# Causal attention in one core: the row maxima from paired three-piece products, exponentials 22 steps behind, three score banks

## The chip, the cores and the metric

One NeuronCore of a Trainium2 chip runs the whole program. The metric is the device time of one execution in microseconds.

## The reference, cut to what matters

The program computes a two-layer network on 2 sequences of 2048 tokens, D = 256. The change touches one stage of it, the causal attention of the second layer, 16 heads of width 16:

```python
        q = proj(wq, bq)
        k = proj(wk, bk)
        v = proj(wv, bv)
        scale = 1.0 / np.sqrt(HD).astype(np.float32)
        scores = jnp.einsum('bhqd,bhkd->bhqk', q, k) * scale
        mask = jnp.triu(jnp.full((t, t), NEG, jnp.float32), k=1)
        attn = jax.nn.softmax(scores + mask, axis=-1)
        out = jnp.einsum('bhqk,bhkd->bhqd', attn, v)
        out = out.transpose(0, 2, 1, 3).reshape(b, t, d)
        return out @ wo + bo
```

The stage delivers `out` before its last transposition and `wo`, in fp32, for the stage behind it.

## The kernel before

`phase_qkv` computes q, k and v in chunks of 512 tokens. It splits q and k into three bf16 pieces each, whose sum is the fp32 value (`piece`), and stores them to a DRAM tensor `qk_pieces` (L1007). `phase_attention` (L1129) then works on 8 groups of 4 heads (`GH`): index i runs over 4 blocks of 128 channels, `a` over the two halves of a block. Tiles Q, K and Vg hold two groups, `a` = 0 and 1.

A group has 4 chunks of 512 queries, taken from c = 3 down to 0. A chunk has steps n = 0 .. 4(c+1)-1, so a group has 16+12+8+4 = 40 steps. In each step two different things are done, for two different groups:

- Row maxima (`maxima`, L1218 to L1231) of the group `mxg`: for each of the four heads a product with 128 queries stationary and 512 keys streaming, over 96 rows: six products of pieces (`PAIRS`) stacked. The first four steps of a chunk are on the diagonal: they have 128, 256, 384 and 512 columns and a second product of 128 columns that adds the mask. VectorE reduces each head's bank (L1332). There are three such banks (`MX`).
- Exponentials of the group `eg`, one group behind: transposed scores (`scores_t`, L1192 to L1201), keys stationary and queries streaming, over 99 rows: the 96 and three rows that carry the pieces of the negated maximum. The last four steps of a chunk are diagonal (512, 384, 256, 128 columns, with a mask product). ScalarE takes the exponential of two heads at once, 1024 columns (L1315), from one of two pairs of banks (`ST`), and `pv` (L1204 to L1214) multiplies it, in fp32, by v. The four heads' products in `pv` use four column strips of the array and accumulate in one bank (`OV`); each is recorded as two instructions.

TensorE's order in a step is S M S M S M S M PV (S = scores, M = maxima), and PV is that of the step before. At a chunk's end VectorE makes three bf16 pieces of the negated maxima in six small operations spread over the next reductions (`piece_step`, L1335 to L1351). TensorE turns them (`turn_max`), VectorE copies them (`row`), SyncE sends them by DMA into rows 96 to 98 of Q. `act_out` copies OV, `turn_out` turns it, `out` divides and writes the result over v. There is one group of maxima alone at the start, seven of both, and one of exponentials alone at the end. SyncE's queue also reloads Q and K of a chunk when `qk_free` says that it is done.

## Time and profile before

| | |
|---|---|
| Time, median of 3 executions | 3268.66 us (3267.9 to 3269.92) |
| Profiled execution: span, first to last instruction | 3267.9 us |
| Profiled execution: own time | 3267.9 us (the lowest of the three) |
| TensorE busy with matmuls | 2563.5 us (78%) |
| VectorE busy | 1938.9 us (59%) |
| ScalarE busy | 1305.9 us (40%) |
| GpSimd busy | 48.7 us (1%) |
| Attention, first product to last result | 1231.6 to 2227.1 us |

TensorE is busiest over the span, but the span is made of many stages. Only the attention and the stores before it are touched; the rows that stand below the change show who waits inside it. Matmuls are pipelined: a recorded duration includes the way through the array, so that the distance of two starts, not the duration, is what one costs in a stream. In the rows, PEq, ACTq and DVEq are the sequencers of the engines, and "[0.96 <-ACTq L1314]" means 0.96 us idle until the wait on line 1314 was over.

### The profile page before, as it was taken

Reading aid. Unit: us, or ns where it says so; the run is one execution under the profiler, and the core shown is the slowest. Engines: PE = TensorE matmul, PEld = TensorE weight load, DVE = VectorE, ACT = ScalarE, POOL = GpSimd, SP = SyncE. Lnnn points to the kernel's source line nnn. Section 1 sums busy time; section 2 is a strip of 40 time slices with the busy share of each in tenths; the row PEclk is TensorE's granted clock in tenths of the full one; section 3 lists DMA queues with packets and bytes.
Section 4 is the critical chain, followed back from the end, with each engine's and each line's share of the span. In section 5 each row is a group of like instructions: output and inputs, shape, how many; then the busy total and the mean of one; then the engine's idle time right before and its main releaser. Section 6 shows DMA issues by size and latency. Waiting matters only on the chain. (4 is left out here: it accounts for less than half of the span.)

```text
span 3267.9 us, 42926 instructions
## 1 busy us (share of the span) xinstructions
PE 2563.5 (78%) x12543; PEld 1378.2 (42%) x12543; DVE 1938.9 (59%) x4351; ACT 1305.9 (40%) x2332; POOL 48.7 (1%) x69
## 2 busy tenths in 40 slices
PE   3188459995989758999999999995368787758796
PEld 1133236663557422334334333323235554445564
DVE  6859944444122448888878877824834469972323
ACT  2134323332331440566656656672135554412212
POOL 0000000000000002000000000000000000000000
PEclk7599779997999875899999999997689998969989
DMA  2100010000000132010111011001000000000000
GB/s 82 55 0 0 0 39 14 13 13 13 1 0 1 39 117 77 11 31 21 31 31 30 22 31 38 4 2 34 0 1 1 1 1 1 1 30 0 26 0 26
DMA packets 70599, 68.16 MB, mean 21 GB/s; under 512 B 12689, under 2 KB 68241, under 8 KB 70417
## 3 DMA queue, kind: packets, MB, share of 16 engines
q1 hardware_dynamic: 70416, 65.93, 6.8%
q8 instruction: 91, 1.49, 0.2%
q14 instruction: 92, 0.75, 0.1%
HBM read 48.72 MB, written 16.78 MB: 20 GB/s over the span
## 5 line engine op out<-in xcount | busy, mean ns | idle before, releaser
L1332 DVE TENSOR_REDUCE att_mx<-att_MX 128x1 f32<-128x512 f32 (+3 forms) x1280 | 706.8, 605 | 140.1 <-DVEq L1330 134.2
L1315 ACT ACTIVATE att_Pr<-att_ST 128x1024 f32<-128x1024 f32 (+3 forms) x640 | 550.8, 894 | 334.3 <-ACTq L1314 331.9
L1227 PE MATMUL att_MX<-att_K,att_Q 96*128 96x512 bf16 (+3 forms) x1280 | 469.5, 370 | 53.8 <-PEq L1224 49.9
L1196 PE MATMUL att_ST<-att_Q,att_K 99*128 99x512 bf16 (+3 forms) x1280 | 435.3, 353 | 16.1 <-PEq L1268 14.5
L1210 PE MATMUL att_OV<-att_Pr,att_Vg 128*32 128x512 f32 (+3 forms) x2560 | 301.1, 542 | 0.1
L1196 PEld LDWEIGHTS att_ST<-att_Q,att_K 99*128 99x128 bf16 x1280 | 122.4, 98 | 283.7 <-issue 232.7
L1227 PEld LDWEIGHTS att_MX<-att_K,att_Q 96*128 96x128 bf16 x1280 | 126.6, 99 | 226.2 <-issue 177.9
L712 PE MATMUL cmx_pF<-cmx_xm,cmw_Wfk 128*128 128x512 f32 x256 | 129.3, 653 | 22.5 <-PEq L710 22.5
L922 PE MATMUL ffn_pF<-ffn_fT,ffn_w1T 128*128 128x512 f32 x256 | 117.7, 616 | 17.3 <-PEq L920 17.3
L721 PE MATMUL cmx_pO<-cmw_Wfv,cmx_kf 128*128 128x256 f32 x512 | 114.6, 380 | 7.2 <-PEq L719 7.2
L1230 PE MATMUL att_MX<-att_above,identb 128*128 128x128 bf16 x512 | 119.5, 234 | 0.0
L938 PE MATMUL ffn_pO<-ffn_w2T,ffn_g 128*128 128x256 f32 x512 | 111.7, 379 | 0.0
L961 DVE TENSOR_TENSOR ffn_o<-ffn_pO,ffn_b 128x256 f32<-128x256 f32 x32 | 13.6, 425 | 165.0 <-DVEq L960 165.0
L1199 PE MATMUL att_ST<-att_below,identb 128*128 128x128 bf16 x512 | 110.8, 220 | 0.0
L634 ACT ACTIVATE cmx_kf<-cmx_pF 128x512 f32<-128x512 f32 x64 | 38.2, 597 | 178.8 <-ACTq L633 178.8
L1890 ACT ACTIVATE lgt_Pr<-lgt_pS,lgt_mx 128x128 f32<-128x128 f32 x256 | 89.9, 377 | 46.4 <-ACTq L1888 46.4
L721 PEld LDWEIGHTS cmx_pO<-cmw_Wfv,cmx_kf 128*128 128x128 f32 x512 | 96.2, 190 | 22.3 <-issue 9.8
L487 PE MATMUL wkv_ps<-hT,wkv_Wb 128*128 (+1 forms) x192 | 102.7, 618 | 0.0
L938 PEld LDWEIGHTS ffn_pO<-ffn_w2T,ffn_g 128*128 128x128 f32 x512 | 96.8, 190 | 13.3 <-issue 0.5
L1578 PE MATMUL rts_pA<-rts_Wo,rts_aT 128*128 128x256 f32 x128 | 46.5, 542 | 63.7 <-PEq L1574 63.7
L1850 PE MATMUL lgt_pu<-lgt_xT,lgw_Wq 128*128 128x512 f32 x128 | 71.5, 712 | 27.2 <-PEq L1842 27.2
L2446 DVE TENSOR_REDUCE hvy_mx<-hvy_pu 128x1 f32<-128x512 f32 x32 | 22.1, 689 | 115.8 <-DVEq L2445 115.8
(331 smaller groups left out, 4049.9 us busy)
## 6 DMA issues: line engine op xcount, KB each, us to landing
qk_pieces<-qkv_piece SPq DMA_DIRECT2D x48, 256.0 KB, 2.8
att_Q<-qk_pieces SPq DMA_DIRECT2D x192, 64.0 KB, 2.2
att_K<-qk_pieces SPq DMA_DIRECT2D x192, 64.0 KB, 2.2
nrm_xin<-in_x SPq DMA_DIRECT2D x8, 512.0 KB, 3.8
cmx_xin<-in_x SPq DMA_DIRECT2D x8, 512.0 KB, 3.8
out<-x SPq DMA_DIRECT2D x8, 512.0 KB, 2.9
nrm_wmod<-in_L_wmod SPq DMA_DIRECT2D x2, 1536.0 KB, 10.0
ffw_w<-in_w SPq DMA_DIRECT2D x2, 1024.0 KB, 6.9
```

Of the source, the lines that this page charges most:

```text
L487: mm = pe.matmul(ps[:, n, o], W[shift][n][:, k, o * P:(o + 1) * P], hT[:, k, s, bass.ds(i * CH + 1 - shift, CH)], start=(k == shift == 0), ...
L712: mm = pe.matmul(pF[:, o % 2], Wfk[:, k, o * P:(o + 1) * P], xm[:, s, 0, k], start=(k == 0), stop=(k == KD - 1))
L721: mm = pe.matmul(pO[:, j % 2, 0:D], kf[:, k, j * P:(j + 1) * P], Wfv[:, k], start=(k == 0), stop=(k == KH - 1))
L922: mm = pe.matmul(pF[:, m % 4], w1T[:, k, m * P:(m + 1) * P], fT[:, s, k], start=(k == 0), stop=(k == KD - 1))
L938: mm = pe.matmul(pO[:, j % 2, 0:D], g[:, s, k, j * P:(j + 1) * P], w2T[:, k], start=(k == 0), stop=(k == KH - 1))
L1196: mm = pe.matmul(ST[:, e % 2, hh, r0:], K[0:ROWS, eg[1], n // CT, h, n % CT * P:(n % CT + 1) * P], Q[0:ROWS, eg[1], c, h, r0:], start=True ...
L1199: mm = pe.matmul(ST[:, e % 2, hh, r0:r0 + P], identb[:], below[:], start=False, stop=True)
L1210: mm = pe.matmul(OV[32 * h:32 * h + 32, r0:], Vg[:, a, n, h], Pr[:, (e + h // 2) % 4, h % 2, r0:], start=(n == 0), stop=(n == CT * c + CT ...
L1227: mm = pe.matmul(bank[:, 0:cols], Q[0:KQ, mxg[1], c, h, rr * P:(rr + 1) * P], K[0:KQ, mxg[1], w, h, 0:cols], start=True, stop=not last)
L1230: mm = pe.matmul(bank[:, cols - P:cols], identb[:], above[:], start=False, stop=True)
L1315: act.activation(Pr[:, e % 4, :, r0:], ST[:, e % 2, :, r0:], ACT.Exp).then_inc(p_ready, 1)
L1332: return dve.tensor_reduce(mx[:, c % 2, h * CT + rr, w:w + 1], MX[:, (u[0] - 1) % 3, 0:cols], AX.X, ALU.max)
```

## The change

In words, and with the names of the diff:

- The maxima need only three products of pieces (48 rows). Heads 0 and 1 lie at partitions 0 to 47, heads 2 and 3 at 64 to 111. A product of each half, M for short, is issued one after the other into two neighbouring banks (`MX[:, u % 2, half]`), and VectorE reduces both banks with one instruction. There are two such double banks, and two pairs to a step (p = 0 and 1).
- The scores keep all six products. Rows are laid out anew: 99 for heads 0 and 1, and 115 for heads 2 and 3, 16 of these rows zero.
- Exponentials are one head each (512 columns) from three banks (`st_bank`, x % 3), and TensorE waits before nearly every score product for the exponential three heads before (`exps_before`).
- TensorE's order in a step is M(0), S, S, S, S, M(1), PV of the step before.
- The exponentials run 22 steps (`LAG`) behind the maxima, in place of a whole group; the stage ends 24 steps after the last maxima.
- The pieces of the negated maximum are made on GpSimd, in four operations; the negation goes into the reduction. Turns come two steps after a chunk's end.
- `qk_pieces` has another order, so that `phase_qkv` stores each piece in two DMAs, 12 to a step in place of 6. A chunk of Q and K is loaded with 12 DMAs as before, the row of maxima with 2 in place of 3.
- Before the first load SyncE waits for four memsets (`filled`): two of K's rows on GpSimd, two of K's and Q's rows on VectorE, each of 8192 bf16 elements to a partition.

```diff
@@ phase_qkv
-                                sp.dma_start(S["qk"][m, n, 2 * s:2 * s + 2, :, bass.ds(i * CH, CH)].rearrange("m p t -> p m t"),
-                                             piece[:, s, n, 2 * m:2 * m + 2]).then_inc(stored[s], 16)
+                                for k in range(KD):
+                                    sp.dma_start(S["qk"][m, 2 * s + k, :, n if m == 0 else 2 - n, :, bass.ds(i * CH, CH)],
+                                                 piece[:, s, n, 2 * m + k]).then_inc(stored[s], 16)
@@ phase_attention
+    STEPS = [(c, n) for c in range(NC)[::-1] for n in range(CT * (c + 1))]
+    NS = len(STEPS)
+    LAG = 22
+    MAIN, REST = 3 * DA, 3 * DA
+    ENDS = {c: max(j for j, s in enumerate(STEPS) if s[0] == c) for c in range(NC)}
+    MAX_TURN = {(ENDS[c] + 2) % NS: c for c in range(NC)}
+    OUT_TURN = {(ENDS[c] + LAG + 2) % NS: c for c in range(NC)}
...
-        Pr = r.sb("Pr", [P, 4, 2, CH])
+        Pr = r.sb("Pr", [P, 2, GH, CH])
...
-        ST = r.ps("ST", [P, 2, 2, CH])
-        MX = r.ps("MX", [P, 3, CH])
+        ST = r.ps("ST", [P, 3, CH])
+        MX = r.ps("MX", [P, 2, 2, CH])
         OV = r.ps("OV", [P, CH])
...
+        def st_bank(x):
+
+            return 1 if x == HEADS - 1 else x % 3
+
+        def exps_before(x, first):
+
+            if first and x < 3:
+                return 0
+            return {HEADS - 1: 2, 0: 0, 1: 2, 2: 0}.get(x, 1)
...
+            def maxima(c, n, p):
+                rr, w = n % CT, c - n // CT
+                last = n // CT == 0
+                cols = (rr + 1) * P if last else CH
...
+                pe.wait_ge(mx_free, 1)
+                pe.sem_inc(mx_free, -1)
+                bank = MX[:, u[0] % 2]
+                u[0] += 1
+                for half in range(2):
+                    k = slice(64 * half, 64 * half + MAIN)
+                    mm = pe.matmul(bank[:, half, 0:cols], Q[k, mxg[1], c, 2 * half + p, rr * P:(rr + 1) * P],
+                                   K[k, mxg[1], w, 2 * half + p, 0:cols], start=True, stop=not last)
+                if last:
+                    for half in range(2):
+                        mm = pe.matmul(bank[:, half, cols - P:cols], identb[:], above[:], start=False, stop=True)
+                mm.then_inc(mx_done, 1)
+
+            def scores_t(eg, e, h):
+                c, n = STEPS[e]
+                x = GH * e + h
+                need = exps_before(x, first and eg is mxg)
+                if need:
+                    pe.wait_ge(p_ready, need)
+                    pe.sem_inc(p_ready, -need)
                 r0 = (n - CT * c) * P if n >= CT * c else 0
...
+                rows = MAIN + 3 + REST if h < 2 else 64 + MAIN + 3
+                bank = ST[:, st_bank(x)]
+                mm = pe.matmul(bank[:, r0:], K[0:rows, eg[1], n // CT, h, n % CT * P:(n % CT + 1) * P],
+                               Q[0:rows, eg[1], c, h, r0:], start=True, stop=(n < CT * c))
...
+            for j in range(NS if mxg is not None else LAG + 2):
+                eg, e = now_at(j, mxg, old)
+                if mxg is not None:
+                    maxima(*STEPS[j], 0)
                 if eg is not None:
...
+                    for h in range(GH):
+                        scores_t(eg, e, h)
+                if mxg is not None:
+                    maxima(*STEPS[j], 1)
+                eg, e = before_at(j, mxg, old)
+                if eg is not None:
...
+                    pv(eg, e)
+                t_max, t_out = turns_at(j, mxg, old)
+                if t_max is not None:
+                    turn_max()
+                if t_out is not None:
...
+                    turn_out()
...
+                for h in range(GH):
+                    act.wait_ge(st_done, 1)
+                    act.sem_inc(st_done, -1)
+                    act.activation(Pr[:, e % 2, h, r0:], ST[:, st_bank(GH * e + h), r0:], ACT.Exp).then_inc(p_ready, 1)
+                    if n == 0 and h == 2 and not (first and e == 0):
+                        act_out(act, (c + 1) % NC)
...
+            def pieces():
+                pool.wait_ge(mneg_ready, 1)
+                pool.sem_inc(mneg_ready, -1)
+                ch.link(pool.tensor_copy(mp[:, :, 0], mneg[:]))
+                ch.link(pool.tensor_tensor(mrest[:], mneg[:], mp[:, :, 0], ALU.subtract))
+                ch.link(pool.tensor_copy(mp[:, :, 1], mrest[:]))
+                pool.tensor_tensor(mp[:, :, 2], mrest[:], mp[:, :, 1], ALU.subtract).then_inc(mp_ready, 1)
...
+                sp.wait_ge(filled, 4)
                 for a in range(2):
...
+                pool.memset(K[96:P, :, :, 2:4], 1.0).then_inc(filled, 1)
+                pool.memset(K[0:DA, :, :, 2:4], 0.0).then_inc(filled, 1)
...
+                dve.memset(K[32:64, :, :, 0:2], 1.0).then_inc(filled, 1)
+                dve.memset(Q[0:DA, :, :, 2:4], 0.0).then_inc(filled, 1)
+                dve.sem_inc(mx_free, 2)
```

## Rows read from the trace of the kernel before

**Rows 1.** The page's costliest groups, the exponentials (busy, mean; idle before, releaser).
```profile
L1315 ACT ACTIVATE att_Pr<-att_ST 128x1024 f32<-128x1024 f32 (+3 forms) x640 | 550.8, 894 | 334.3 <-ACTq L1314 331.9
```

**Rows 2.** Busy by stage: maxima alone, both, exponentials alone (engines, TensorE clock, DMA).
```profile
1231.00:1322.00 91.00, 84.74 (x228) 20.19 (x229) 87.29 (x181) 0.00 (x0) 14.14 (x10) 0.52 0.24 61
1322.00:2140.00 818.00, 792.42 (x5495) 311.89 (x5495) 656.43 (x1449) 497.32 (x588) 8.57 (x24) 0.99 0.10 25
2140.00:2228.00 88.00, 79.16 (x583) 23.89 (x581) 7.12 (x35) 69.70 (x86) 0.00 (x0) 1.00 0.00 1
```

**Rows 3.** Timeline of TensorE, one full step (start, length, operation).
```profile
1575.37 0.39 PE L1196 MATMUL att_ST<-att_Q,att_K 99*128 99x512 bf16 x1
...
1575.82 0.38 PE L1196 MATMUL att_ST<-att_Q,att_K 99*128 99x512 bf16 x1
...
1576.97 0.38 PE L1227 MATMUL att_MX<-att_K,att_Q 96*128 96x512 bf16 x1
1577.27 1.07 PE L1210 MATMUL att_OV<-att_Pr,att_Vg 128*32 128x512 f32 x8
1578.27 0.39 PE L1196 MATMUL att_ST<-att_Q,att_K 99*128 99x512 bf16 x1
```

**Rows 4.** Timeline of ScalarE, the same step.
```profile
1576.33 1.94 ACT L1315 ACTIVATE att_Pr<-att_ST 128x1024 f32<-128x1024 f32 x2 [0.96 <-ACTq L1314]
```

**Rows 5.** Timeline of GpSimd: one copy of v to a group.
```profile
1564.52 1.43 POOL L1442 COPY att_Vg<-hT 128x256 f32 x4 [113.47 <-POOLq L1439]
1685.87 1.43 POOL L1442 COPY att_Vg<-hT 128x256 f32 x4 [119.92 <-POOLq L1439]
```

**Rows 6.** Groups by form: ScalarE and VectorE at each width; a two-bank reduction.
```profile
L1315 ACT ACTIVATE att_Pr<-att_ST 128x1024 f32<-128x1024 f32 x448 | 438.2, 1022 | 223.3 <-ACTq L1314 222.4
L1315 ACT ACTIVATE att_Pr<-att_ST 128x512 f32<-128x512 f32 x64 | 37.8, 597 | 34.9 <-ACTq L1314 34.9
L1315 ACT ACTIVATE att_Pr<-att_ST 128x256 f32<-128x256 f32 x64 | 24.1, 383 | 51.9 <-ACTq L1314 51.9
L1332 DVE TENSOR_REDUCE att_mx<-att_MX 128x1 f32<-128x512 f32 x896 | 554.6, 684 | 70.0 <-DVEq L1330 66.6 <-PE att_MX L1227 1.3
L1898 DVE TENSOR_REDUCE lgt_mx<-lgt_pS 128x8 f32<-128x1024 f32 x32 | 39.2, 1225 | 36.1 <-DVEq L1897 36.1
```

**Rows 7.** Timeline in a later stage: fp32 products over all rows, then over half.
```profile
2461.00 1.06 PE L1937 MATMUL lgt_pu<-ident,lgt_Pr 128*128 128x128 f32 x8
2461.99 1.16 PE L1880 MATMUL lgt_pS<-hT 64*128 64x128 f32 x16
```

**Rows 8.** Timeline, exponentials alone: one wait for an exponential.
```profile
2149.72 2.98 ACT L1315 ACTIVATE att_Pr<-att_ST 128x1024 f32<-128x1024 f32 x3
2150.88 0.59 PE L1196 MATMUL att_ST<-att_Q,att_K 99*128 99x512 bf16 x2 [0.25 <-PEq L1268]
```

**Rows 9.** Timeline of TensorE: the two turns after a chunk.
```profile
1683.33 0.24 PE L1239 MATMUL att_MX<-identb,att_mp 128*48 128x128 bf16 x1
...
1683.99 0.38 PE L1196 MATMUL att_ST<-att_Q,att_K 99*128 99x512 bf16 x1
```

**Rows 10.** Timeline: GpSimd's memset, the first product, later groups, the last result.
```profile
1225.09 13.75 POOL L1431 MEMSET att_K<- 3x16384 bf16 x1
1231.60 0.26 PE L1227 MATMUL att_MX<-att_K,att_Q 96*128 96x128 bf16 x1 [33.04 <-PEq L1224]
...
1321.67 0.59 PE L1196 MATMUL att_ST<-att_Q,att_K 99*128 99x512 bf16 x1 [0.81 <-PEq L1263]
...
2140.76 1.04 PE L1196 MATMUL att_ST<-att_Q,att_K 99*128 99x512 bf16 x4
...
2226.51 0.62 DVE L1368 TENSOR_TENSOR hT<-att_MX,att_rden 128x64 f32<-128x64 f32 x4
```

**Rows 11.** Groups of DMA stores: the count and the issue's length.
```profile
L1007 SPq DMA_DIRECT2D qk_pieces<-qkv_piece x48: 372/400/733, 1108.5 to 1217.9; - x48
```

**Rows 12.** Timeline of VectorE while there are maxima alone.
```profile
1274.07 6.07 DVE L1332 TENSOR_REDUCE att_mx<-att_MX 128x1 f32<-128x512 f32 x10 [0.35 <-DVEq L1330]
```

More of the change, by code:

```diff
@@ L1164, in load @@
[L1164 to L1182 removed]
+        LOADS = 16 * 12
@@ L1184, in sp_group @@
                     sp.sem_inc(qk_free, -1)
-                    load(sp, nxt[0], nxt[1], c)
-        LAST = 2 * sum(CT * (c + 1) for c in range(NC))
-        def pe_group(pe, eg, mxg, before=None, first=False):
-            def scores_t(c, n, e, hh):
+                    load(sp, fresh[0], fresh[1], c)
+            renew(3)
+            if old is not None:
+                max_rows(sp, old[1], 0)
+            renew(2)
+            max_rows(sp, g[1], 3)
+            renew(1)
+            renew(0)
@@ new lines, in sp_group, with now_at, before_at, turns_at @@
+            max_rows(sp, g[1], 2)
+            max_rows(sp, g[1], 1)
+        def now_at(j, mxg, old):
+            return (mxg, j - LAG) if j >= LAG else (old, NS + j - LAG)
+        def before_at(j, mxg, old):
+            return (mxg, j - LAG - 1) if j > LAG else (old, NS + j - LAG - 1)
+        def turns_at(j, mxg, old):
+            t_max = t_out = None
+            if j in MAX_TURN and (old if MAX_TURN[j] == 0 else mxg) is not None:
+                t_max = MAX_TURN[j]
+            if j in OUT_TURN and (mxg if OUT_TURN[j] == NC - 1 else old) is not None:
+                t_out = OUT_TURN[j]
+            return t_max, t_out
@@ L1198, in scores_t, with pv @@
                 if n >= CT * c:
-                    mm = pe.matmul(ST[:, e % 2, hh, r0:r0 + P], identb[:], below[:], start=False, stop=True)
-                if hh:
-                    mm.then_inc(st_done, 1)
-            def pv(c, n, e, a):
-                if n == 0 and (c < NC - 1 or before is not None):
+                    mm = pe.matmul(bank[:, r0:r0 + P], identb[:], below[:], start=False, stop=True)
+                mm.then_inc(st_done, 1)
+            def pv(eg, e):
+                c, n = STEPS[e]
+                if n == 0 and not (first and e == 0 and eg is mxg):
@@ L1401, in dve_group @@
-            if u[0] % 3 and mxg is not None:
-                dve.sem_inc(mx_free, -u[0] % 3)
-            if mxg is None:
-                out(0, eg)
-        N2 = 2 * B
+            for j in range(NS if mxg is not None else LAG + 2):
+                if mxg is not None:
+                    c, n = STEPS[j]
+                    maxima(c, n, 0).then_inc(mx_free, 1)
+                    last = maxima(c, n, 1)
+                    if j == ENDS[c]:
+                        ch.link(last)
+                        dve.sem_inc(mx_free, 1)
+                        dve.tensor_reduce(mneg[:].rearrange("p s x -> p (s x)"),
+                                          mx[:, c % 2, :, :, :, 0:c + 1].rearrange("p s h r w -> p (s h r) w"),
+                                          AX.X, ALU.max, negate=True).then_inc(mneg_ready, 1)
+                    else:
+                        last.then_inc(mx_free, 1)
+                t_max, t_out = turns_at(j, mxg, old)
+                if t_max is not None:
+                    row(t_max)
+                if t_out is not None:
+                    out(t_out, mxg if t_out == NC - 1 else old)
@@ new lines, in pool_vg, with pool_group @@
+        def pool_vg(pool, i, a):
+            src = V[:, bass.ds(i, 1), :, 64 * a:64 * a + 64].rearrange("p a j n -> p (a j) n")
+            for h in range(GH):
+                last = pool.tensor_copy(Vg[:, a, :, h, 0:DA], src[:, :, h * DA:(h + 1) * DA])
+            last.then_inc(vg_ready, 1)
+            pool.drain()
+        def pool_group(pool, fresh):
+            ch = Chain(pool, mp_steps)
+            def pieces():
[5 more added lines that the diff above has]
+                pool.tensor_tensor(mp[:, :, 2], mrest[:], mp[:, :, 1], ALU.subtract).then_inc(mp_ready, 1)
+            pieces()
+            if fresh is not None:
+                pool.wait_ge(vg_free, 1)
+                pool.sem_inc(vg_free, -1)
+                pool_vg(pool, fresh[0], fresh[1])
+            for _ in range(NC - 1):
+                pieces()
```

309 lines of the change are left out of this document (106 added, 203 removed).

## The prediction

> **What bounds the kernel now.** I first read the page's groups: ScalarE is busy 551 us with the attention's exponentials and idle 334 before them [rows 1], so it waits for someone. The busy times by stage say why: while maxima and exponentials run together, TensorE is busy 792 of 818 us at a granted clock of 0.99, which is the 2.4 GHz level, VectorE 656 and ScalarE 497 [rows 2]. So TensorE's own work sets the pace there, and a product taken off it can be worth its streaming time. Maxima alone are VectorE's (87 of 91 us), exponentials alone are shared by TensorE and ScalarE [rows 2]. The timeline gives a full step: eight products, scores and maxima in turn, 0.22 us apart, and a PV; the next step starts 2.90 us later [rows 3]; ScalarE works 1.94 us of it [rows 4]. The copies of v, one to a group, lie 114.9 or 121.4 us apart [rows 5].
>
> **Does that add up?** A head streams 24x512 + 4x(512+384+256+128) = 17,408 columns in a group. At 0.218 us for 512 columns four heads' scores are 29.8 us and the maxima 29.8. An fp32 instruction passes its columns twice (128 columns in 0.113 us [rows 7], at 2.4 GHz), and PV has two for a head, four heads side by side: 4 x 512 / 2400 = 0.853 us, 29.0 in a group. Masks: 16 steps x 8 x 0.0555 = 7.1. Around PV the array changes its layout: the product before PV takes 0.30, so 0.09 too much, and PV 1.00, so 0.15 [rows 3]; 40 x 0.24 = 9.6. Together 105.3 of 114.9. The turns are 0.17 + 0.49 us four times, 2.6 [rows 9]; 7.0 are left, mostly TensorE waiting for a maxima bank. The stage with both lasts 2140.8 - 1321.7 = 819.1, that is 7 x 114.9 and 14.7 of loop ends (the copies that are farther apart) [rows 5, 10].
>
> **Part 1: TensorE's work after.** Scores 29.8, PV 29.0, masks 7.1 and the 9.6 around PV stay. The maxima become 80 pairs to a group. If two half-height products run side by side they cost one: 17,408 x 2 columns, 14.9 us, saving 14.9. Do they? Before, no bf16 product does this. In a later stage fp32 products of 64 rows, heads taken from the two halves in turn, take (1.16-0.27)/15 = 0.059 us each, full-height ones of the same 128 columns (1.06-0.27)/7 = 0.113 [rows 7]. So I take it that they do. The price is the change of layout: maxima now stand between PV and the scores, and between the scores and PV, so two more changes per step, and 16 more in the diagonal steps, where M(1)'s full-height mask stands in between: 96. Bounds from the nearest rows: 0.09 (into PV) and 0.15 (out of it) [rows 3]; nothing at all is the lower bound if half-height layouts switch for free. The entry into the half-height products in the later stage also shows about 0.1: 0.99 from the eight to the sixteen, of which 8 x 0.113 = 0.90 is streaming [rows 7]. I take 0.12: 11.5 us. TensorE's work is then 101.9, only 3.4 less than 105.3.
>
> The Trainium skill (TensorEngine Tiling (Array Packing), Key Properties) says that changing the tiling mode drains TensorE. The trace agrees around PV, with 0.09 and 0.15 us. By the page's theoretical doubling alone, without the drains, the same work would be 90.4.
>
> **Part 2: the wait that takes its place.** This decides. Scores go to three banks, one head each, so S3, the fourth score of a step, waits for the exponential of S0 of the same step. S0 is only just issued: from a score's start to its exponential's is 0.51 us (the second of a pair starts at 1575.82, ScalarE at 1576.33) [rows 3, 4]. The exponential of 512 columns is 0.60 [rows 6], and from an exponential's end to the next score is 0.14: the first of three starts at 2149.72, ends 1.02 later, and the score follows at 2150.88 [rows 6, 8]. That makes 1.25 us from S0 to S3, where streaming needs 3 x 0.218 = 0.65. So TensorE stands 0.59 us in each full step, with M(1), PV, M(0) and the next step's scores queued behind the wait in its in-order queue. Nothing covers it: the ready PV of the step before stands behind S3. In a diagonal step it is 0.47 (at 512 columns 1.29 - 0.82, at 128 columns 0.81 - 0.34; narrow exponentials are shorter, 0.38 at 256 [rows 6]). A group: 24 x 0.59 + 16 x 0.47 = 21.7.
>
> Before, TensorE waited for a pair two exponentials back, and never in a full step [rows 3]. ScalarE isn't the bound itself: 160 exponentials at 0.555 to 0.24 us apart are 79 us of a group. Nor is VectorE: a reduction over two banks is 1.225 us for 1024 columns [rows 6], less 0.09 of overlap (0.684 long, but 0.598 apart) [rows 6, 12], 2.28 us in a full step of over 3.
>
> **Part 3: a group.** 101.9 + 21.7 = 123.6. Turns 2.6. After a turn the bank order flips and M(0) needs the reduction of the last M(1), some 0.2 us late: 8 x 0.2 = 1.6. The 7.0 us of bank waits mostly go, as VectorE has 0.9 us of slack in each step; bounds 0 and 7.0, I take nothing beyond the 1.6. **128 us in place of 114.9.** A full step is 2.61 of work and 0.59 of waiting: 3.2 us in place of 2.90.
>
> **Part 4: the stage.** Maxima alone now last 22 steps at VectorE's pace: 14 x 2.28 + 8 diagonal ones at 1.46 (256 to 1024 columns) = 43.6, with a turn 45, in place of 90.1. The first group's other 18 steps, with exponentials, 18 x 3.2 = 57.6. Seven more groups 896. Loop ends 14.7 as before (the loops have as many rounds). Then 24 steps of exponentials alone: a full one is 1.25 + S3 0.22 + 0.09 + 1.00 = 2.56; ten of them 25.6, twelve diagonal ones 2.2 in the mean, 26, with turns and the end 56 (before: a whole group in 86.3 [rows 10]). Sum 45 + 57.6 + 896 + 14.7 + 56 = 1069, against 2227.1 - 1231.6 = 995.5: +74.
>
> **Part 5: the start.** SyncE's first loads were issued without a wait, and the first product started at 1231.6 [rows 10]. Now they wait for memsets: on GpSimd two of 8192 bf16 elements, where 16,384 took 13.75 us [rows 10]: +13.8. VectorE's two, in parallel, are not in the trace; at GpSimd's rate they are as long, at its reduction's 1.06 ns an element (1.225 less 0.684 for 512 [rows 6]) 17. I take 13.8 and keep 0 to 17 for what may be hidden. Before that, the last step's stores are 12 at 0.40 us or more in place of 6 [rows 11]: +2.7. The others hide, as 48 stores, six to a step, spread over 109 us [rows 11]. Together +16.5.
>
> **Edits at nothing.** The pieces on GpSimd: four small operations, each below the 0.36 us of its 256-element copies [rows 5], so under 3 us, while two steps (6 us) pass before the turn; if that cover went, 4 turns a group would wait. GpSimd's copy of v waits for `vg_free` between pieces, half a group early. VectorE loses 24 operations a group, but isn't the bound. SyncE's reloads stand ahead of rows of maxima, whose turn comes at least five steps (16 us) before use.
>
> **The sum.** 74 + 16.5 = +90.5. The profiled execution's time is its span, 3267.9, 0.8 below the median of the runs; 3268.7 + 90.5 = **3359 us**. A change under 0.2% (6.5 us) can't be told from none here.
>
> **Rivals.** (a) *The halves don't run side by side.* Against it [rows 7]; for it, those are fp32 and of 64 rows. Each group's maxima then cost 14.9 more, in the same chain: 7.5 x 14.9 = 112 more, 3471. This is also the case in which the change doesn't do what it says. (b) *The other side: the exponentials keep ahead.* If S3 found its bank free, only TensorE's work would count: 101.9 + 4.2 = 106 a group, stage 45 + 18 x 2.65 + 7 x 106 + 14.7 + 47 = 896, with the start -83: 3186. It decides from the point where S0 to S3 takes under 0.65 us; the rows' 0.51 + 0.60 + 0.14 speak against it, since the exponential's 0.60 alone nearly fills that. (c) *Layout changes cost nothing*, the chain as forecast: 11.5 less a group, 7.5 x 11.5 = 86 less, 3273, no difference. The 0.09 and 0.15 around PV speak against it. (d) *The clock.* Maxima alone ran at 0.52, near the 1.2 GHz level, with TensorE streaming 0.22 of each 0.60 us [rows 2, 12]; streaming in a full step falls from 90% to about 67%. Exponentials alone kept 1.00 with waits of this kind [rows 2, 8]. If it fell for a tenth of the stage, every full step there would cost 2.1 us more, some 60 in all: 3420.
>
> **How the numbers follow.** Forecast 0.74, (a) 0.08, (b) 0.06, (c) 0.05, (d) 0.07. Changes of layout at 0.09 to 0.15 move a group by 2.9 either way, bank waits by -1.6 to +5.4: 7.5 groups make -34 to +62; the memsets -14 to +3. Range 3315 to 3425, which takes in (d) and leaves out (a), (b), (c). Faster 0.07, same 0.03, slower 0.90.
>
> **What would show it.** Right: full steps of 3.2 us; TensorE waiting about 0.6 us before the fourth score, by `p_ready`'s wait; ScalarE idle about 1.1 us in a step; pairs of maxima starting nearly together; copies of v 128 us apart; the first product 16 us later. Wrong: halves 0.22 us apart (a); no wait before S3 (b); PV to M(0) to S0 without a gap (c); half-rate stretches in the clock row (d). If bank waits by VectorE return in full steps, Part 3's last term is wrong.

## The result, and the profile after

The changed kernel takes 3417.75 us, the median of 4 executions (3415.98 to 3418.97), beside 3269.29 us of the kernel before on the same chip (4 executions): a ratio of 1.0455, 95% interval 1.044 to 1.0469. Forecast was 3359 us, range 3315 to 3425. The sign and the range held, the size did not: +90.5 was forecast, +148.5 came. The profiled spans are 3417.3 and 3267.9, +149.4.

The costliest groups of the page, after (columns as in [rows 1]):

```profile
L1369 DVE TENSOR_REDUCE att_mx<-att_MX 128x2 f32<-128x1024 f32 (+3 forms) x640 | 672.7, 1064 | 292.5 <-DVEq L1367 280.7
L1356 ACT ACTIVATE att_Pr<-att_ST 128x512 f32<-128x512 f32 (+3 forms) x1280 | 586.1, 538 | 412.1 <-ACTq L1355 401.1
L1273 PE MATMUL att_ST<-att_Q,att_K 99*128 99x512 bf16 (+7 forms) x1280 | 368.2, 354 | 131.6 <-PEq L1269 129.1
L1256 PE MATMUL att_MX<-att_K,att_Q 48*128 48x512 bf16 (+3 forms) x1280 | 240.6, 371 | 94.9 <-PEq L1251 94.4
```

The third line has the new wait: TensorE is idle for 129 us ahead of score products, until the wait on L1269, which is the wait for exponentials. The 94 us of L1251 are mostly the wait for the first product (66) and VectorE's pace while there are maxima alone.

Busy times by stage, after (maxima alone, both, exponentials alone; columns as in [rows 2]):

```profile
1294.00:1342.80 48.80, 29.88 (x124) 8.06 (x125) 44.29 (x46) 0.00 (x0) 0.83 (x4) 0.50 0.41 111
1342.80:2317.60 974.80, 842.15 (x5834) 266.40 (x5832) 661.14 (x796) 562.22 (x1221) 33.39 (x144) 0.98 0.08 21
2317.60:2377.00 59.40, 47.29 (x350) 15.44 (x349) 5.08 (x23) 41.09 (x94) 0.83 (x4) 1.00 0.01 1
```

With both kinds of work TensorE was busy for 97% of the stretch before [rows 2] and is for 86% now, at a granted clock of 0.98, the 2.4 GHz level.

One full step on TensorE's timeline, after, from PV to PV, which answers to [rows 3]:

```profile
1635.05 1.06 PE L1286 MATMUL att_OV<-att_Pr,att_Vg 128*32 128x512 f32 x8
1636.05 0.39 PE L1256 MATMUL att_MX<-att_K,att_Q 48*128 48x512 bf16 x2
1636.37 0.82 PE L1273 MATMUL att_ST<-att_Q,att_K 99*128 99x512 bf16 x3
1637.63 0.38 PE L1273 MATMUL att_ST<-att_Q,att_K 115*128 115x512 bf16 x1 [0.44 <-PEq L1269]
1637.94 0.39 PE L1256 MATMUL att_MX<-att_K,att_Q 48*128 48x512 bf16 x2
1638.26 1.06 PE L1286 MATMUL att_OV<-att_Pr,att_Vg 128*32 128x512 f32 x8
```

And the same step on ScalarE:

```profile
1636.89 2.06 ACT L1356 ACTIVATE att_Pr<-att_ST 128x512 f32<-128x512 f32 x4 [1.36 <-ACTq L1355]
```

The step is 3.21 us, 2.90 before. From the first score (1636.37) to the fourth (1637.63) are 1.26 us, where three products stream for 0.65: a stand of 0.61 us. The row says 0.44, because it counts idle time only from the end of the third product's record, which lies 0.16 us behind the point where the next product could start. Two half-height products take 0.39 us, as long as one product's record, and the next product starts 0.32 us after they start: side by side, and a change of layout of 0.10.

The copies of v on GpSimd, one to a group, after (see [rows 5]):

```profile
1476.25 1.42 POOL L1416 COPY att_Vg<-hT 128x256 f32 x4 [18.64 <-POOLq L1434]
1604.43 1.42 POOL L1416 COPY att_Vg<-hT 128x256 f32 x4 [18.57 <-POOLq L1434]
1741.23 1.42 POOL L1416 COPY att_Vg<-hT 128x256 f32 x4 [20.56 <-POOLq L1434]
```

128.2 and then 136.8 us apart, where they were 114.9 and 121.4. The stage with both kinds of work ran at the 2.4 GHz level but for short stretches. Here are two of them, after (columns as in [rows 2]):

```profile
1343.00:1353.00 10.00, 8.69 (x27) 1.47 (x25) 5.75 (x6) 5.72 (x10) 0.00 (x0) 0.50 0.00 1
1664.00:1670.00 6.00, 4.56 (x20) 1.18 (x20) 0.85 (x2) 2.06 (x4) 0.00 (x0) 0.50 0.34 94
```

A granted clock of 0.50 is the 1.2 GHz level. The first belongs to a stretch that began while there were maxima alone. In the seven groups behind it there are five, 3 to 10 us long and 34 us together; before, there were two of 6.8 us. Four of the five follow a place where TensorE started nothing for 1.9 to 4.0 us, as did both of the kernel before (5.3 and 3.5 us).

**Where the 149.4 us went**, by marks on both timelines (VectorE's first work of the phase that computes q, k and v; VectorE's first work of the attention; its first product; its last result):

| stretch | before | after | change | forecast |
|---|---|---|---|---|
| up to the phase of q, k and v | 1067.3 | 1064.1 | -3.2 | 0 |
| q, k, v and their stores | 156.6 | 201.9 | **+45.3** | +2.7 |
| start of the attention to its first product | 7.7 | 28.1 | +20.4 | +13.8 |
| attention | 995.5 | 1082.3 | +86.8 | +74 |
| everything behind it | 1040.8 | 1040.9 | +0.1 | 0 |

Most of what the forecast missed is in the second line, ahead of the attention. The stores of pieces, after (one line of a group by source; ns min/median/max; compare [rows 11]), and the DMA view of their stretch (40 slices of 4.05 us; share of time busy in tenths, and GB/s):

```profile
L1006 SPq DMA_DIRECT2D qk_pieces<-qkv_piece x96: 603/621/856, 1105.0 to 1259.4; - x96
```

```profile
DMA  0145000354000453000452001540002440005555
GB/s 0 47 154 163 25 0 0 89 156 144 0 0 0 127 161 101 0 0 12 148 162 66 0 0 44 163 156 26 4 0 81 157 150 1 0 21 167 182 185 190
```

The same view of the kernel before, 1105 to 1222 us:

```profile
DMA  0491000491000590000680000870000960005995
GB/s 0 160 341 42 0 0 0 155 341 42 0 0 0 198 339 0 0 0 0 228 310 0 0 0 0 276 262 0 0 0 0 322 216 0 0 0 196 344 341 196
```

One store of before is two now. An issue takes 0.62 us in place of 0.40, and the DMA engines stand at 4 to 5 tenths and some 160 GB/s (up to 190 at the end of the phase), where they reached 9 tenths and 340. A step of this phase takes 23.3 us in place of 17.3, and ScalarE, which fills the buffer of pieces, waits 8.62 us for the stores where it waited 2.35. Its timeline, first after, then before:

```profile
1164.21 0.69 ACT L1024 ACTIVATE qkv_full<-qkv_pF,qkw_bqk 128x512 f32<-128x512 f32 x1 [8.62 <-ACTq L1023]
```

```profile
1149.49 0.69 ACT L1025 ACTIVATE qkv_full<-qkv_pF,qkw_bqk 128x512 f32<-128x512 f32 x1 [2.35 <-ACTq L1024]
```

The wait that the rows name (L1023, L1024 before) is for TensorE's projection, which had ended some 10 and 6 us earlier. The wait in front of it is for the stores of the same buffer, and their data stop moving by 1164.0 and 1149.0, just before ScalarE starts.

The start of the attention, after (GpSimd, VectorE, SyncE and TensorE):

```profile
1265.98 6.92 POOL L1455 MEMSET att_K<- 32x8192 bf16 x1 [1265.05 <-POOLq L57]
1266.02 6.96 DVE L1501 CAST identb<-ident 128x128 bf16<-128x128 f32 x1 [20.02 <-PEq L57]
1272.95 6.91 POOL L1456 MEMSET att_K<- 16x8192 bf16 x1
1274.74 6.88 DVE L1502 MEMSET att_K<- 32x8192 bf16 x1 [1.76 <-issue]
...
1282.53 3.47 DVE L1503 MEMSET att_Q<- 16x4096 uint32 x1 [0.90 <-issue]
...
1286.03 2.69 SPq L1191 DMA_DIRECT2D att_Q<-qk_pieces  x6
...
1294.08 0.29 PE L1256 MATMUL att_MX<-att_K,att_Q 48*128 48x128 bf16 x2 [66.06 <-PEq L1251]
```

GpSimd's two memsets take the 13.8 us that were forecast. VectorE's end later, at 1286.00, and the loads follow at once: its conversion of the identity took 6.96 us, ending with GpSimd's first memset, and 1.76 and 0.90 us stand ahead of its own two. VectorE's second memset is recorded as 4096 words of 4 bytes, though the program writes 8192 bf16 zeros.

### The profile page after: what moved, and what is told of

Same layout as the page of the kernel before. It is cut to its first block and busy times, and to the rows that moved or that the text cites. A ratio compares the mean times of both kernels' runs of the same rounds, so it can differ in the third digit from the quotient of the medians.

```text
span 3417.3 us, 43053 instructions
## 1 busy us (share of the span) xinstructions
PE 2528.7 (74%) x12543; PEld 1318.9 (39%) x12543; DVE 1915.7 (56%) x3553; ACT 1342.0 (39%) x2972; POOL 75.4 (2%) x198
## 5 line engine op out<-in xcount | busy, mean ns | idle before, releaser
L1369 DVE TENSOR_REDUCE att_mx<-att_MX 128x2 f32<-128x1024 f32 (+3 forms) x640 | 672.7, 1064 | 292.5 <-DVEq L1367 280.7
L1356 ACT ACTIVATE att_Pr<-att_ST 128x512 f32<-128x512 f32 (+3 forms) x1280 | 586.1, 538 | 412.1 <-ACTq L1355 401.1
L1273 PE MATMUL att_ST<-att_Q,att_K 99*128 99x512 bf16 (+7 forms) x1280 | 368.2, 354 | 131.6 <-PEq L1269 129.1
L1256 PE MATMUL att_MX<-att_K,att_Q 48*128 48x512 bf16 (+3 forms) x1280 | 240.6, 371 | 94.9 <-PEq L1251 94.4
L1273 PEld LDWEIGHTS att_ST<-att_Q,att_K 99*128 99x128 bf16 (+1 forms) x1280 | 112.7, 98 | 349.3 <-issue 317.8
L1256 PEld LDWEIGHTS att_MX<-att_K,att_Q 48*128 48x128 bf16 x1280 | 63.9, 93 | 358.7 <-issue 354.6
L922 PE MATMUL ffn_pF<-ffn_fT,ffn_w1T 128*128 128x512 f32 x256 | 116.8, 613 | 17.3 <-PEq L920 17.3
L1276 PE MATMUL att_ST<-att_below,identb 128*128 128x128 bf16 x512 | 102.8, 220 | 0.0
L2285 PE MATMUL hvy_pu<-xn,hvy_G 128*128 x384 | 89.2, 397 | 0.0
## 6 DMA issues: line engine op xcount, KB each, us to landing
qk_pieces<-qkv_piece SPq DMA_DIRECT2D x96, 128.0 KB
```

Of the source, the lines that this page charges most:

```text
L922: mm = pe.matmul(pF[:, m % 4], w1T[:, k, m * P:(m + 1) * P], fT[:, s, k], start=(k == 0), stop=(k == KD - 1))
L1256: mm = pe.matmul(bank[:, half, 0:cols], Q[k, mxg[1], c, 2 * half + p, rr * P:(rr + 1) * P], K[k, mxg[1], w, 2 * half + p, 0:cols], start=T ...
L1273: mm = pe.matmul(bank[:, r0:], K[0:rows, eg[1], n // CT, h, n % CT * P:(n % CT + 1) * P], Q[0:rows, eg[1], c, h, r0:], start=True, stop=(n ...
L1276: mm = pe.matmul(bank[:, r0:r0 + P], identb[:], below[:], start=False, stop=True)
L1356: act.activation(Pr[:, e % 2, h, r0:], ST[:, st_bank(GH * e + h), r0:], ACT.Exp).then_inc(p_ready, 1)
L1369: return dve.tensor_reduce(mx[:, c % 2, :, p, rr, w], MX[:, (u[0] - 1) % 2, :, 0:cols], AX.X, ALU.max)
```

## The experiments

The theory after this reading had three parts: (1) the attention is longer because TensorE stands at the wait for the exponential three heads before, with a ready PV queued behind it; (2) the stores are slower through the shape of their target in DRAM more than through their number; (3) the memsets delay the first load. For the whole, the rivals were a cost of the half-height pairs themselves and of exponentials of one head each. The kernel before, run beside each group of experiments, took between 3264.53 and 3270.31 us in the median, so that a few us between an experiment and the changed kernel are not told by the times alone.

### The wait: PV ahead of the fourth score

```diff
-                    for h in range(GH):
+                    for h in range(GH - 1):
                         scores_t(eg, e, h)
...
+                    pv(beg, be)
...
+                    scores_t(eg, e, GH - 1)
```

> The changed kernel with PV of the step before issued between the third and the fourth score, so that the fourth score's wait for an exponential is covered by PV's 0.85 us. My theory (the in-order queue behind that wait sets the step): the first to fourth score takes 0.65 + 0.09 + 0.85 + 0.15 = 1.75 us, more than the 1.25 us of the exponential chain, so the wait goes; a full step falls from 3.21 us to TensorE's own 2.61, or about 2.73 if VectorE's double banks bind next; a group from 128 to about 109 us, 7.45 groups: 3418 - 142 = 3276 us. Rival (ScalarE's 1280 single exponentials or VectorE are the pace, and TensorE's wait only reflects it): under 20 us less, 3400 us.

3350.19 us, ratio 1.0252 (1.0217 to 1.0288): 67 us of the 148 are back, and 3276 was wrong. TensorE's timeline, one full step:

```profile
1615.58 1.06 PE L1286 MATMUL att_OV<-att_Pr,att_Vg 128*32 128x512 f32 x8
1616.58 0.39 PE L1273 MATMUL att_ST<-att_Q,att_K 115*128 115x512 bf16 x1
1616.90 0.72 PE L1256 MATMUL att_MX<-att_K,att_Q 48*128 48x512 bf16 x4
1617.55 0.82 PE L1273 MATMUL att_ST<-att_Q,att_K 99*128 99x512 bf16 x3
1618.30 1.07 PE L1286 MATMUL att_OV<-att_Pr,att_Vg 128*32 128x512 f32 x8
```

No wait is left in it and it takes 2.72 us, less than the 2.90 of before: where scores don't wait, the change does what it says. But the pair M(1) and the next step's M(0) now come back to back. TensorE's waits from 1390 to 2070 us (us in total, times, longest), first of this kernel, then of the changed one:

```profile
PE att_MX L1256 <- PEq L1251: 54.4, 63, 3.0
PE att_ST L1273 <- PEq L1269: 5.7, 12, 1.0
```

```profile
PE att_ST L1273 <- PEq L1269: 82.8, 202, 1.7
PE att_MX L1256 <- PEq L1251: 8.8, 13, 3.7
```

The wait for exponentials fell from 82.8 to 5.7 us, and a wait for VectorE's two double banks, 54.4 us, took much of its place. So (1) is shown, and the gain behind it is limited by a second wait.

### The same with the pairs of maxima spread: S, S, S, M(0), PV, S, M(1)

```diff
+                    if mxg is not None:
+                        maxima(*STEPS[j], 0)
...
+                    pv(beg, be)
...
+                    scores_t(eg, e, GH - 1)
                 if mxg is not None:
                     maxima(*STEPS[j], 1)
```

> The changed kernel in the order S, S, S, M(0), PV, S, M(1): PV and one pair of maxima stand under the wait of the fourth score, and VectorE's two double banks are filled some 1.2 us apart instead of next to each other as in the experiment that moved PV alone (2.72 us a full step, 121.6 a group, waits for maxima banks 63 us). Theory (what held that experiment above TensorE's 102 us of work was the bunching of both pairs before two banks): one more change of layout a step, +0.1 us or 4 a group, but the bank waits of some 10 a group go: about 2.71 in a full step, 115 to 117 a group, 3310 us. Rival (diagonal steps and turns are held up by something else): 121 to 125 a group, 3350 to 3375 us.

3333.75 us, ratio 1.0207 (1.0177 to 1.0236). The wait for maxima banks fell to 9.2 us and the one for exponentials is 20.7 us in the same stretch, so the rival came nearer. The copies of v lie 120.2 us apart in the mean (1463.25 to 2064.40, five groups), 132.0 in the changed kernel and 117.2 before. In this order, too, a group with half-height pairs is no shorter than before. Its full steps take mostly 2.88 to 2.95 us, before 2.90. An estimate from the rows: two products fewer save 0.44 us of streaming in a full step, three changes of layout more than before take 0.3 of it, and what is left of the two waits takes the rest.

### Slower exponentials

```diff
                     act.sem_inc(st_done, -1)
+                    act.activation(junk[:, (GH * e + h) % 8], ident[:, 0:64], ACT.Copy)
                     act.activation(Pr[:, e % 2, h, r0:], ST[:, st_bank(GH * e + h), r0:], ACT.Exp).then_inc(p_ready, 1)
```

> The changed kernel with a small extra ScalarE copy of 64 columns between each wait for a score and its exponential, some 0.2 us each. ScalarE stands idle 1.36 us in each full step, and four such copies are 0.8 us. Theory (only the first exponential of a step lies in the chain S0, exponential, S3): each step grows by one copy, not by four and not by none: 3.21 to about 3.4 us, 298 + 24 steps x 0.2 = +60 to +70 us, 3485 us. Rival A (ScalarE's own work is the pace): +0.8 a step, 3670 us. Rival B (ScalarE has room, its length doesn't matter): 3418 us.

3481.26 us, ratio 1.0648 (1.0627 to 1.067), 63.5 us above the changed kernel, though ScalarE still idles 0.67 to 1.05 us ahead of each four exponentials in the steps around this one. TensorE's timeline:

```profile
1640.11 0.81 PE L1274 MATMUL att_ST<-att_Q,att_K 99*128 99x512 bf16 x3
1641.51 0.38 PE L1274 MATMUL att_ST<-att_Q,att_K 115*128 115x512 bf16 x1 [0.58 <-PEq L1270]
```

The copy ahead of the exponential puts 0.15 us into the chain, and the fourth score comes 1.40 us after the first in place of 1.26. Full steps grow from 3.21 to 3.35 us, by one copy and not by four. It is the latency of one exponential that sets the step. Over 322 steps 0.14 us are 45 of the 63.5; where the other 18 arise is not shown.

### The stores: the new order in DRAM alone, the split alone

Kernel before, with the new order and 12 stores to a step:

```diff
-sp.dma_start(S["qk"][m, n, 2 * s:2 * s + 2, :, bass.ds(i * CH, CH)].rearrange("m p t -> p m t"),
-             piece[:, s, n, 2 * m:2 * m + 2]).then_inc(stored[s], 16)
+for k in range(KD):
+    sp.dma_start(S["qk"][m, 2 * s + k, :, n, :, bass.ds(i * CH, CH)],
+                 piece[:, s, n, 2 * m + k]).then_inc(stored[s], 16)
```

> The kernel before with only the new order of the DRAM tensor: 12 stores a step, each to 8 heads x 16 rows, the loads adapted in their source alone. Theory (such a store runs on half the DMA engines, 160 GB/s in place of 340, and the stores of a step are in the chain of the phase that stores q and k): the phase is about 6 us longer in each of 7 steps and at its end, +43 to +45 us: 3313 us. Rival (the number of loads, memsets or the stage itself makes that time): no difference, 3269 us.

Kernel before, with 12 stores in the old order (`S["qk"][m, n, 2 * s + k, :, ...]`):

> The kernel before with each store cut in two, in the old order of the DRAM tensor: 12 stores a step, each to 128 rows at one distance. Theory (it is the shape of the target, not the number of stores): the stores run at 340 GB/s, a step's issue takes 12 x 0.4 = 4.8 us in place of 3.5, about 1.3 us more in each step, +9 to +12 us: 3280 us. Rival (it is the number of stores): +45 us, 3314 us.

3320.37 us, ratio 1.0161 (1.0128 to 1.0194), +50; and 3283.2 us, ratio 1.0037 (1.0026 to 1.0049), +13. The rates in the DMA view (GB/s in 40 slices), new order first, split alone second:

```profile
GB/s 0 9 144 156 92 0 0 10 147 158 86 0 0 11 149 157 87 0 0 19 148 155 79 0 0 31 145 153 72 0 0 34 145 157 66 0 0 104 184 188
```

```profile
GB/s 0 0 0 103 257 129 0 0 0 61 258 166 0 0 0 125 259 100 0 0 0 201 249 34 0 0 15 257 212 0 0 0 83 256 146 0 0 15 267 270
```

Twice as many stores cost 13 us, their target's shape 37 more. In the traces the phase that stores them takes 202.5 us with the new order, 169.0 with the split alone and 156.6 before, so 12 and 34 us of it stand in this phase, and the attention behind it is as long as before (994.5 and 996.9 us, 995.5): (2) is shown. The Trainium skill (DMA: Bandwidth & Descriptors, "Why a DMA increments its semaphore by 16 and not by 1") says that a transfer is spread over the largest number of engines, up to 16, that divides the slowest dimension of both sides. The new target is 8 heads by 16 rows, the old one 128 rows, so by that rule 8 engines work in place of 16. The trace agrees as far as it shows this: the engines' mean share stays at or below 5 tenths, where the split alone reached 8 and the kernel before 9. The rate falls less evenly, to 158 from 257 GB/s with stores of the same size, and from 340 with stores twice as large.

### The memsets

All four on VectorE:

```diff
-                pool.memset(K[96:P, :, :, 2:4], 1.0).then_inc(filled, 1)
-                pool.memset(K[0:DA, :, :, 2:4], 0.0).then_inc(filled, 1)
+                dve.memset(K[96:P, :, :, 2:4], 1.0).then_inc(filled, 1)
+                dve.memset(K[0:DA, :, :, 2:4], 0.0).then_inc(filled, 1)
```

> The changed kernel with all four memsets ahead of the first load on VectorE, none on GpSimd. In the changed kernel the first product starts 28.1 us after the stage's start. Theory (VectorE's memsets and its cast wait for GpSimd's long memsets to end; its own price of 8192 bf16 is the 1.8 us left after GpSimd's second one ended): the four are over after 0.4 + 3 x 1.8 + 3.5 = 9 us in place of 20, first product after 17 to 18 us, 10 us less: 3407 us. Rival (VectorE really needs 6.9 us for each): 0.4 + 3 x 6.9 + 3.5 = 24.6, first product after 32 us, 3422 us.

All four over words of 4 bytes, on the engines of the change:

```diff
-                pool.memset(K[96:P, :, :, 2:4], 1.0).then_inc(filled, 1)
+                pool.memset(K[96:P, :, :, 2:4].bitcast(F32), 1.0019378662109375).then_inc(filled, 1)
...
```

> The changed kernel with the four memsets ahead of the first load written as 4096 fp32 words in place of 8192 bf16. Before, VectorE and GpSimd needed 6.9 us for 8192 bf16 each and VectorE 3.47 for 4096 words. Theory (a memset costs 0.84 us per thousand elements on either engine, and VectorE's short cast lasts until GpSimd's first memset ends): GpSimd 2 x 3.5, VectorE 3.5 + 1.8 + 3.5 + 0.9 + 3.5 = 13.2 in place of 20; the first product 21 us after the stage's start in place of 28: 3411 us. Rival (the memsets don't gate the loads): 3418 us.

3432.5 us, ratio 1.0504 (1.0462 to 1.0547), and 3409.46, ratio 1.0438 (1.0402 to 1.0475): 15 us above the changed kernel and 8 below it (6 by the ratios). From the attention's start to its first product are 34.3 and 20.7 us, 28.1 in the changed kernel, so the memsets account for 6 of the 15 us and 7 of the 8; most of the other 9 stand ahead of the attention, where nothing was changed. VectorE's timeline with all four on it, then with the words of 4 bytes:

```profile
1272.45 0.24 DVE L1498 CAST identb<-ident 128x128 bf16<-128x128 f32 x1 [19.65 <-PEq L57]
1274.45 6.88 DVE L1499 MEMSET att_K<- 32x8192 bf16 x1 [1.76 <-issue]
1282.24 3.47 DVE L1500 MEMSET att_K<- 16x4096 uint32 x1 [0.90 <-issue]
```

```profile
1270.03 3.55 DVE L1501 CAST identb<-ident 128x128 bf16<-128x128 f32 x1 [19.87 <-PEq L57]
1274.48 3.47 DVE L1502 MEMSET att_K<- 32x4096 f32 x1 [0.91 <-issue]
```

A memset costs by the element, 6.88 us for 8192 and 3.47 for 4096, whatever their size. The idle time ahead of VectorE's, which the rows put down to "issue", grows with it, 1.76 and 0.90 us; with it VectorE needs 1.05 to 1.07 us for 1000 elements. GpSimd's second memset follows its first within 0.05 us. The conversion takes 0.24 us beside a memset of 0.20 us on GpSimd, and 3.55 and 6.96 us beside memsets of 3.51 and 6.92 us: it ends with them. So (3) is shown; the whole start costs what the slower of two engines needs.

### The old order in DRAM under the changed kernel

Stores as before, and 24 loads to a chunk in place of 12:

```diff
-        LOADS = 16 * 12
+        LOADS = 16 * 24
...
+                    slots = (pair, pair + 1, single, 0, 1, 2)
+                    for j, n in enumerate(slots):
```

> The changed kernel with the old order of the DRAM tensor: 6 stores a step as before, and 24 loads of 16 rows to a chunk in place of 12. Theory (the stores' slow shape costs 45 us in the phase ahead of the attention): that phase returns to 157 us from 202; the first chunk's loads need 12 more issues of 0.45 us, +5: 3418 - 40 = 3378 us. Rival (the loads' shape and number matter in the attention, whose SyncE queue then carries twice the issues, 96 x 0.45 = 43 us of a group's 128): over 3390 us.

3410.79 us, ratio 1.0442 (1.0412 to 1.0473): 7 us back (4 by the ratios), 40 expected. The first product does start 39.7 us earlier, at 1254.37. But the 192 loads of two groups stand in SyncE's queue ahead of the first row of maxima, 5.6 us to twelve. SyncE's timeline, then TensorE's:

```profile
1241.52 5.48 SPq L1193 DMA_DIRECT2D att_Q<-qk_pieces  x12
...
1326.79 5.73 SPq L1193 DMA_DIRECT2D att_K<-qk_pieces  x12
1332.64 33.41 SPq L1202 DMA_DIRECT2D att_Q<-att_mrow  x4
```

```profile
1335.64 1.44 PE L1275 MATMUL att_ST<-att_Q,att_K 99*128 99x512 bf16 x3 [23.40 <-PEq L1322]
```

TensorE waits 23.4 us for that row, and before that three times 3.1 to 4.2 us for the loads of the first group's next chunk. The stores' gain turned into a wait of the loads; the new order in DRAM buys half as many loads with slower stores, and the two orders come out within 7 us of each other.

### All repairs together

The spread order, the old order in DRAM with the first row of maxima issued before the second group's loads, and memsets of words:

> The changed kernel with the causes found taken away together: the order S, S, S, M(0), PV, S, M(1) (3334 us alone), the stores in the old order of the DRAM tensor with 24 loads to a chunk, the loads of the second group spread between the first rows of maxima on SyncE's queue, and memsets by fp32 words. Theory (the stores cost 45 us, and the experiment with the old order alone gave 38 of them back only because 96 more loads stood before the first rows of maxima): 3334 - 45 + 5 - 7 = 3287 us. Rival (24 small loads to a chunk cost as much as they save, wherever they stand): 3320 us.

3292.33 us, ratio 1.007 (1.005 to 1.009), 5 us above what was expected. 125 of the 148 us went away with these parts, and without them the pairs still don't win: the copies of v are 120.2 us apart in the mean, 117.2 before.

### One part of the change alone: the lag

Kernel before, its products, banks, loads and order on TensorE unchanged; only the exponentials 22 steps behind the maxima, the negation in the reduction and the pieces on GpSimd:

```diff
-        def pe_group(pe, eg, mxg, before=None, first=False):
...
+        def now_at(j, mxg, old):
+            return (mxg, j - LAG) if j >= LAG else (old, NS + j - LAG)
...
+                for h in range(GH):
+                    if eg is not None:
+                        scores_t(eg, e, h)
+                    if mxg is not None:
+                        maxima(*STEPS[j], h)
```

> The kernel before with two parts of the change alone: exponentials 22 steps behind the maxima in place of a whole group, and the maxima's pieces on GpSimd two steps before their turn. Products over 96 and 99 rows, the order S M S M S M S M PV, exponentials of two heads from two pairs of banks, three maxima banks, stores and loads are those of before. Theory (these two parts are a gain that the rest of the change hides): 22 steps of maxima alone 48 us, 18 of both 52, seven groups 115 each and 15 of loop ends, 24 steps of exponentials alone 55: 974 us in place of 995.5: 3270 - 22 = 3248 us, perhaps 10 less if VectorE's relief shortens the groups. Rival (the lag itself costs, as scores of full width then meet diagonal maxima in other steps and a turn's wait moves onto the path): 3265 us or more.

3242.74 us, ratio 0.9912 (0.9892 to 0.9932): faster than both, than the kernel before by 0.9%. The first copy of v comes at 1400.30 and the sixth at 1987.44, so groups stay at 117.4 us (before 117.2), and neither the relief of VectorE nor the lag shortens them. What is saved is time in which only one kind of work runs: maxima alone last 48.5 us (90.1 before), exponentials alone 50.0 (87.3).

### Single-head exponentials in that order, with three and with four maxima banks

```diff
-        ST = r.ps("ST", [P, 2, 2, CH])
+        ST = r.ps("ST", [P, 3, CH])
...
-        MX = r.ps("MX", [P, 3, CH])
+        MX = r.ps("MX", [P, 4, CH])
```

The last two lines belong to the second of the two runs.

> The lag-only version (3242.74 us) with one part more of the change: exponentials of one head each from three score banks, in place of exponentials of two heads from two pairs of banks. The order on TensorE stays that of before, a product of the maxima behind each score. Theory (the three banks cost time only through the wait that stands between them and a product issued too late for it): here the fourth score follows the first after three products of 0.22 to 0.23 us and three of the maxima of the same length, about 1.3 us, and the chain from the end of the first score through its exponential to the fourth is 1.25 us, so nothing waits: 3233 to 3253 us, as the lag-only version. Rival (single exponentials or three banks cost time by themselves, in any order): at least 0.1 us in each of about 300 steps, 3270 us or more.

> As the run before, with four banks for the maxima instead of three (3 score banks, 4 of the maxima, 1 of the output, the eight that there are). Theory: what still holds TensorE in the lag-only order is in part the wait for a bank of the maxima while VectorE reduces; with a fourth bank it partly goes, and 0 to 3 us a group come back: 3220 to 3243 us. Rival: VectorE's reductions are the bound of these stretches and a bank more only moves the wait: the same time as with three, within 5 us.

3273.2 us, ratio 1.0014 (1.0004 to 1.0023), and 3235.62 us, ratio 0.9902 (0.9886 to 0.9919). The first is 30 us above the lag alone. That is the time that the rival gave (3270 or more), but not its mechanism, a cost in every step: most full steps take 2.90 us, as in the lag alone. Between the two profiled executions are 25.5 us. 15 of them are in the groups: the last maxima start at 2162.7 in place of 2148.0 us. 9 are in the tail, which lasts 59 in place of 50 us: there no maxima stand between the scores, and the full wait is back. In the groups the cover of 1.31 us fails once a chunk, when ScalarE also copies OV. ScalarE's timeline, then TensorE's; the last row there is another wait, for a bank of the maxima, in the first step of a chunk:

```profile
1445.74 0.60 ACT L1338 ACTIVATE att_O<-att_OV 128x512 f32<-128x512 f32 x1 [0.38 <-ACTq L1337]
```

```profile
1446.97 0.38 PE L1265 MATMUL att_ST<-att_Q,att_K 99*128 99x512 bf16 x1 [0.29 <-PEq L1262]
...
1451.11 0.22 PE L1250 MATMUL att_MX<-att_K,att_Q 96*128 96x128 bf16 x1 [0.52 <-PEq L1247]
```

With a fourth maxima bank the wait on L1247 falls from 12.8 to 1.3 us over 860 us, and the groups to 115.7 us; the tail stays long, at 60 us. The last maxima start 32 us earlier, 28 of them won in the seven groups, which is more than the 11.5 us of recorded waits. The rows understate this wait, as they did above: they count from the end of a record that lies 0.16 us behind the next possible start, and leave out waits shorter than that. Measured by the distance of starts, against the shortest usual distance of the same two kinds of product, the maxima's products came 38 us late in the seven groups with three banks and 10 us with four. That is the whole of the 28 us. This is the fastest version measured, though its interval overlaps that of the lag alone.

## Why the prediction was right, and where it was wrong

**Part 1, TensorE's work: right.** Halves ran side by side (0.39 us for two). A change of layout is 0.09 to 0.10 around the half-height pairs, 0.12 was taken; rival (c), free changes, and rival (a) fall. The terms of a full step's work add up to 2.64 us and not to the 2.61 stated, and the range's lower terms to 3311 and not 3315; neither changes anything.

**Part 2, the wait: right.** 1.25 us from first to fourth score was forecast, 1.26 measured, and a stand of 0.59 forecast, 0.61 measured; taking PV out from behind it removed 77 of 83 us of waits, and 0.15 us on the exponential came out as 63.5 us. Rival (b) falls: it needed 0.65. Its other half, that TensorE's work is then shorter than before, is true of full steps (2.72 us) but not of a group, as VectorE's banks wait next.

**Part 3, a group: right.** 128 was forecast. Groups end with VectorE's last reduction of their maxima; these are the first and the eighth of the eight:

```profile
1404.05 0.18 DVE L1401 TENSOR_REDUCE att_mneg<-att_mx 128x16 f32<-128x16 f32 x1 [0.24 <-DVEq L107]
...
2319.85 0.18 DVE L1401 TENSOR_REDUCE att_mneg<-att_mx 128x16 f32<-128x16 f32 x1 [0.24 <-DVEq L107]
```

The seven groups between them took 128.0, 129.7, 136.7, 128.2, 137.0, 128.2 and 128.0 us. The three long ones are those with stretches at the 1.2 GHz level, and the two longest also begin with a pause at a loop's end.

**Part 4, the stage: 13 short.** The seven groups took 915.8 us, where 896 and 14.7 of loop ends "as before" make 910.7: 5 more. The first group's 18 steps with exponentials took 61.3 where 57.6 was taken, 4 more, its first 10 us at half the clock. Maxima alone took 48.7 (forecast 45), 4 more, and the tail 56.5 (forecast 56).

**Part 5, the start: the step that failed.** "The others hide, as 48 stores, six to a step, spread over 109 us." They did not hide before the change either: ScalarE already waited 2.35 us in a step for the buffer of pieces, which the count and the issue's length [rows 11] don't show. And the price of a store was taken as its issue, while the data ran at half the rate. +2.7 forecast, +45.3 measured; the two runs on the kernel before give +12 for the number and +34 for the shape in this phase. The memsets' term, 13.8 with 0 to 17 kept, measured 20.4: VectorE's pair was the later one. It needed 13.0 us with what stands ahead of each, 1.05 to 1.07 us for 1000 elements as the prediction's upper bound had it, and began 7.0 us late, behind a conversion that shares nothing with GpSimd's memset in the program.

**Rival (d), the clock: seen in small.** The stage with both kept 0.98, with TensorE waiting in every step; a tenth of it was the rival's condition. Its stretches at the 1.2 GHz level are 34 us of the seven groups, 14 before, and the steps and groups that took longer than forecast are those that have them. The same kernel without them was not measured, so what they cost is not shown apart. **The pieces on GpSimd and the reloads** cost nothing, as forecast: four operations of 0.20 to 0.22 us each.

That the time lay inside the range was partly luck: the range was built from the attention's terms, and what filled its upper half came from a phase that it did not cover.

## What to carry to other kernels

When a tuned order gives each result of another engine a certain number of products to hide behind, count the chain (start to start, the operation, the release) against that number again whenever banks, widths or order change: here 1.25 us stood behind 0.65 us of products. A new order of a DRAM tensor is an edit to every phase that writes it: read who waits for those stores, and at which rate their bytes go, not only how long the issue takes. And try the parts of a rewrite one at a time; the lag, with the pieces on GpSimd, was worth 26 us, which the rest of the change hid.

## What the runs showed of the hardware that was not expected

- Stores of 128 rows of 1 KB ran at 257 GB/s into a target of 128 rows and at 158 into one of 8 by 16 rows, with DMA engines busy for 4 to 5 tenths at most.
- A small conversion on VectorE took 0.24 us beside a memset of 0.20 us on GpSimd and 6.96 us beside one of 6.92 us, ending with it. VectorE's own memset of 6.88 us was not longer beside a memset on GpSimd than without one.
- Rows of memsets read 0.84 to 0.86 us for 1000 elements of a partition, of 2 or of 4 bytes, on VectorE and on GpSimd alike; ahead of VectorE's stood 0.90 us for 4096 elements and 1.76 for 8192, so that VectorE needs 1.05 to 1.07 us for 1000.
- Behind a product of 512 columns a wait of TensorE is recorded 0.16 us short (record 0.38, next start possible after 0.22), and a shorter one not at all: where recorded waits for banks fell by 11.5 us, starts came 28 us earlier in all.
